# A graph kernel's edge stage in chunks: each fetched once, TensorE takes two chunks at a time

**Profile.** How to read it: one execution, slowest core, us unless ns; L and a number is a source line. 1 busy time by engine, 2 the same in 40 slices (tenths; PEclk the granted TensorE clock), 3 DMA queues, 4 the chain that set the end, 5 groups by cost and what they waited for, 6 DMA issues and landing times.

```text
span 1602.2 us, 29550 instructions
## 1 busy us (share of the span) xinstructions
PE 1486.2 (93%) x9056; PEld 829.8 (52%) x9056; DVE 992.9 (62%) x1868; ACT 769.3 (48%) x1671; POOL 806.9 (50%) x779
## 2 busy tenths in 40 slices
PE   6959999999999999889999997999999999989995
PEld 3437767777777777534444472333333333335553
DVE  7526889889889988843000042777777777773215
ACT  3316767777767777333002010555555555553312
POOL 2227888777777777230000002777777777760000
PEclk9978999999999999889999998999999999999998
DMA  6877777777778778601000015888888888870001
GB/s 226 257 205 224 219 217 229 221 216 228 224 218 227 220 233 237 251 1 66 1 0 0 0 59 127 254 258 251 250 250 250 237 237 238 238 201 1 0 0 64
DMA packets 153210, 273.74 MB, mean 171 GB/s; under 512 B 66250, under 2 KB 93282, under 8 KB 152352
## 3 DMA queue, kind: packets, MB, share of 16 engines
q0 software_dynamic: 56784, 188.63, 39.8%
q1 hardware_dynamic: 95776, 82.49, 17.7%
q10 hardware_dynamic: 496, 0.74, 0.1%
HBM read 255.55 MB, written 18.92 MB: 171 GB/s over the span
## 4 chain that ended last, share of the span: by engine, by line
PE 68%; DMA 18%; DVE 6%; issue 3%; POOL 2%; ACT 2%; SPq 1%; ACTq 0%; DVEq 0%; POOLq 0%
DMA rows<-x_tab,src_idx 9%; PE ps L1582 8%; DMA gat<-xl_tab,src_idx 8%; PE ps L1598 8%; PE ps L1489 7%; PE ps L1614 6%; PE ps L1623 6%; PE ps L1437 6%; PE ps L1445 5%; PE ps L1460 5%; PE ps L1681 4%; PE ps L1661 4%; PE ps L1424 3%; DVE rows L1233 2%; PE ps L1605 1%
## 5 line engine op out<-in xcount | busy, mean ns | idle before, releaser
L521 POOL DMA_INDIRECT gat<-xl_tab,src_idx x352 | 416.8, 1184 | 175.9 <-DMA xl_tab<-xl_sb 55.3
L558 POOL DMA_INDIRECT rows<-x_tab,src_idx x352 | 333.3, 947 | 113.5 <-issue 57.8
L752 ACT ACTIVATE rows<-rows 128x512 f32<-128x512 f32 x352 | 221.9, 630 | 208.1 <-DVE rows L1233 205.9
L1233 DVE TENSOR_TENSOR rows<-rows,ps 128x512 f32<-128x512 f32 x352 | 237.4, 685 | 114.7 <-DMA rows<-x_tab,src_idx 70.4
L639 ACT ACTIVATE zr<-ps 128x512 f32<-128x512 f32 x352 | 199.9, 596 | 106.1 <-PE ps L1445 105.4
L1088 DVE TENSOR_TENSOR gat<-gat 128x1024 f32<-128x1024 f32 x176 | 204.0, 1220 | 56.5 <-ACT gat L657 56.5
L1623 PE MATMUL ps<-rows,onehot 128*64 128x256 f32 x1408 | 203.6, 399 | 27.8 <-ACT rows L752 26.4
L1437 PE MATMUL ps<-ident_r,gat_r 128*128 128x128 f32 x1408 | 182.2, 250 | 44.1 <-DMA gat<-xl_tab,src_idx 43.9
L1614 PE MATMUL ps<-We,eaT 64*128 64x512 f32 x704 | 200.6, 647 | 0.0
L1437 PEld LDWEIGHTS ps<-ident_r,gat_r 128*128 128x128 f32 x1408 | 154.8, 146 | 71.9 <-issue 32.6
L1623 PEld LDWEIGHTS ps<-rows,onehot 128*64 128x64 f32 x1408 | 79.6, 136 | 206.4 <-DVE onehot L1209 90.2
(11 more groups left out here) (279 smaller groups left out, 1748.4 us busy)
## 6 DMA issues: line engine op xcount, KB each, us to landing
rel_all<-rel_tab SPq DMA_DIRECT2D x176, 128.0 KB
ea_g<-ea_pad SPq DMA_DIRECT2D x176, 64.0 KB
ea_pad<-in_edge_attr_dram SPq DMA_DIRECT2D x10, 1000.0 KB, 6.7
gat<-xl_tab,src_idx POOLq DMA_INDIRECT x352, 4.1
rows<-x_tab,src_idx POOLq DMA_INDIRECT x352, 3.9
W_sb<-in_L_gnn_W_dram SPq DMA_DIRECT2D x4, 1024.0 KB, 14.1
W_sb<-in_L_gnn_W_dram SPq DMA_DIRECT2D x16, 256.0 KB, 5.2
pen<-pen_tab SPq DMA_DIRECT2D x176, 8.0 KB
```

The costliest lines, as they stand in the source:

```text
L521: g.indirect_dma_start(out=gat[:, ring_of(i, u), :], out_offset=None, in_=xl_tab[:, :], in_offset=bass.IndirectOffsetOnAxis(ap=src_idx[:, ...
L558: g.indirect_dma_start(out=rows2[:, t % RING, :], out_offset=None, in_=x2_tab[:, :], in_offset=bass.IndirectOffsetOnAxis(ap=src_idx[:, t:t ...
L752: a.activation(rows2[:, t % RING, :], rows2[:, t % RING, :], ACT.Relu).then_inc(S["m2_ready"], 1)
L1233: v.tensor_tensor(rows2[:, t % RING, :], rows2[:, t % RING, :], ps[:, pr_bank[t % 4], :], ALU.add).then_inc(S["t_ready"], 1)
```

**Starting point.**

| | before |
|---|---|
| median of three runs | 1602.46 us |
| profiled execution, its own time | 1604.02 us |
| span of the profile | 1602.2 us |
| mean granted TensorE clock | 0.964 |
| PE, DVE, ACT, POOL busy in the span | 93%, 62%, 48%, 50% |
| window 988 to 1432 us: PE, DVE, ACT, POOL busy | 417.44, 327.57, 239.15, 331.08 us |
| the same window: DMA share, rate | 0.84, 243 GB/s |

**Reference program.**

```python
edge_index = jnp.stack([src, dst])                      # 40000 edges, dst sorted
x = _layernorm(x + L0(x, edge_index, ...))              # attention layer and feed-forward
# L1, the layer of the edge stage:
msg = relu(x[src] + edge_attr_64 @ W_e + b_e)           # [40000, 512]
aggr = segment_sum(msg, dst, num_segments=1250)
h = (1.0 + eps) * x + aggr
h = silu(batchnorm(h @ V1 + c1))                        # 512 -> 1024
h = silu(batchnorm(h @ V2 + c2))                        # 1024 -> 512
x = _layernorm(x + h)
```

**Patch.** The gathers, the additions and the projections now run over the 313 tiles of the 157 chunks, each once; the 176 steps pick their chunk's place in a ring of 25 chunks by a table computed in the setup (`place_i`). The rectification writes to a separate ring of four steps (`msg`) in place of the ring of gathered rows. On TensorE two chunks are turned, four tiles projected, and then two steps summed. The edge features are read from the input itself, and the padded copy is gone. The source lists are put into the layout of chunks once more, by two loads, four transposes and a copy. The accumulator moves to another place in memory and is loaded at once when all rows are ready, and `V2` is loaded after the accumulator has been turned.

```diff
@@ -34,7 +34,9 @@
 RING_A = 3 * BT
-RING = 24
+RC = 25
+MSG = 4
+TE = (E + P - 1) // P
 LEAD = 6
...
@@ -222,17 +221,22 @@
 
-        rd = [z_xr]
-        acc2 = put(rd, "acc2", [P, NW, SB])
+        rd = [z_xr + FC * F1 * 4 + 1024]
         ea_g = put(rd, "ea_g", [P, 4, 2 * ED])
         eaT = put(rd, "eaT", [P, 2, P])
         We2 = put(rd, "We2", [P, D])
-        assert rd[0] <= z_xr + FC * F1 * 4
-        onehot2 = view(z_xr + FC * F1 * 4 + 8 * D, "onehot2", [P, 4, 2, WD])
-        rows2 = view(z_gat, "rows2", [P, RING, D])
-        assert RING * D * 4 <= z_xr - z_gat
+        onehot2 = put(rd, "onehot2", [P, 4, 2, WD])
+        assert rd[0] <= z_zr
+        rows2 = view(z_hT, "rows2", [P, RC, 2, D])
+        assert z_hT + RC * 2 * D * 4 <= z_xr + FC * F1 * 4
+        msg = view(z_zr + NT * D * 4, "msg", [P, MSG, 2, D])
+        assert MSG * 2 <= NT
+        src_rows_i = view(z_gat + (F1 // P + 4) * D * 4, "src_rows_i", [P, 2, CE], I32)
+        src_rows = view(z_gat + (F1 // P + 4) * D * 4 + 8 * CE, "src_rows", [P, 2, CE])
         V1_sb = view(z_hid, "V1_sb", [P, FC, F2])
         V2_sb = view(z_hid + FC * F2 * 4, "V2_sb", [P, F2 // P, D])
+        acc2 = view(z_hid + FC * F2 * 4, "acc2", [P, NW, SB])
+        assert z_hid + FC * F2 * 4 + NW * SB * 4 <= 229344
         uT = view(z_gat, "uT", [P, F2 // P, NP])
...
@@ -315,11 +318,6 @@
 
-            def copy_edges(t):
-                part = slice(t * E // NT, (t + 1) * E // NT)
-                sp.dma_start(ea_pad[part, :].rearrange("(a b) c -> a (b c)", a=32),
-                             ea[part, :].rearrange("(a b) c -> a (b c)", a=32)).then_inc(S["ea_pad_in"], 16)
-
             def store_left(t):
...
@@ -341,7 +339,6 @@
                 move_right(t)
-                copy_edges(t)
                 if t == NT - 3:
...
@@ -384,6 +380,11 @@
 
+            for b in range(2):
+                n = min(P, NC - b * P)
+                sp.dma_start(src_rows_i[0:n, b, :], src_pad[b * P * CE:(b * P + n) * CE].rearrange("(c e) -> c e", e=CE)
+                             ).then_inc(S["src_rows_in"], 16)
+
             def store_table(t0, t1):
...
@@ -393,14 +394,15 @@
                 sp.dma_start(We2[half * ED:(half + 1) * ED, :], W_e[:, :]).then_inc(S["we_in"], 16)
-            sp.wait_ge(S["ea_pad_in"], 16 * NT)
-            sp.wait_ge(S["pad_in"], 5 * 16)
-            def edge_features(G):
-                if G >= 4:
-                    sp.wait_ge(S["ea_p"], G - 3)
-                s = sp.value_load(off_i[0:1, G:G + 1], min_val=0, max_val=EP - CE)
-                sp.dma_start(ea_g[:, G % 4, :].rearrange("p (k c) -> p k c", k=2),
-                             ea_pad[bass.ds(s, CE), :].rearrange("(k p) c -> p k c", p=P)).then_inc(ea_in[G % 4], 16)
+
+            def edge_features(c):
+                if c >= 4:
+                    sp.wait_ge(S["ea_p"], c - 3)
+                if c < NC - 1:
+                    sp.dma_start(ea_g[:, c % 4, :].rearrange("p (k c) -> p k c", k=2),
+                                 ea[c * CE:(c + 1) * CE, :].rearrange("(k p) c -> p k c", p=P)).then_inc(ea_in[c % 4], 16)
+                else:
+                    sp.dma_start(ea_g[0:E - c * CE, c % 4, 0:ED], ea[c * CE:E, :]).then_inc(ea_in[c % 4], 16)
 
...
@@ -410,21 +412,17 @@
                 edge_features(G)
-            sp.wait_ge(S["scl_ready"], 1)
-            by_window(0, NT - 2)
             store_table(NT - 2, NT)
-            for t in range(NT - 2, NT):
-                sp.wait_ge(S["scl_ready"], t - NT + 4)
-                by_window(t, t + 1)
-            sp.wait_ge(S["u_ready"], NT)
-            for G in range(4, NG):
-                edge_features(G)
-                if G % 8 == 0 and G // 8 <= FC:
-                    c = G // 8 - 1
-                    sp.dma_start(V1_sb[:, c, :], V1[c * P:(c + 1) * P, :]).then_inc(S["v_in"], 16)
-                if G % 8 == 0 and FC < G // 8 <= FC + F2 // P:
-                    c = G // 8 - 1 - FC
-                    sp.dma_start(V2_sb[:, c, :], V2[c * P:(c + 1) * P, :]).then_inc(S["v2_in"], 16)
+            sp.wait_ge(S["scl_ready"], 3)
+            by_window(0, NT)
+            for c in range(4, NC):
+                edge_features(c)
+                if c % 8 == 0 and c // 8 <= FC:
+                    b = c // 8 - 1
+                    sp.dma_start(V1_sb[:, b, :], V1[b * P:(b + 1) * P, :]).then_inc(S["v_in"], 16)
+            sp.wait_ge(S["hh_p"], 2 * (NW // 4))
+            for b in range(F2 // P):
+                sp.dma_start(V2_sb[:, b, :], V2[b * P:(b + 1) * P, :]).then_inc(S["v2_in"], 16)
 
...
@@ -549,16 +546,17 @@
             pool.sem_inc(S["gate"], 1)
-            for t in range(T):
-                if t >= RING:
-                    pool.wait_ge(S["ag2_done"], t - RING + 1)
+            pool.wait_ge(S["src2_ready"], 1)
+            for t in range(TE):
+                if t % 2 == 0 and t // 2 >= RC:
+                    pool.wait_ge(S["m2_ready"], 2 * (t // 2 - RC + NW))
                 if t >= LEAD:
                     pool.wait_ge(S["t_ready"], t - LEAD + 1)
                     pool.sem_inc(S["gate"], 1)
                 g.indirect_dma_start(
-                    out=rows2[:, t % RING, :], out_offset=None, in_=x2_tab[:, :],
+                    out=rows2[:, t // 2 % RC, t % 2, :], out_offset=None, in_=x2_tab[:, :],
                     in_offset=bass.IndirectOffsetOnAxis(ap=src_idx[:, t:t + 1], axis=0),
-                ).then_inc(gath[t % RING], 16)
+                ).then_inc(gath[t % RING_A], 16)
 
...
@@ -585,10 +583,9 @@
                           dst.rearrange("(p f) -> p f", p=16)).then_inc(S["pad_in"], 16)
-            act.wait_ge(S["cst"], 4)
+            act.wait_ge(S["cst"], 3)
             act.dma_start(dst_pad[E:EP].rearrange("(p f) -> p f", p=4), pads_i[:]).then_inc(S["pad_in"], 16)
             act.dma_start(src_pad[E:EP].rearrange("(p f) -> p f", p=4), padz_i[:]).then_inc(S["pad_in"], 16)
-            act.dma_start(ea_pad[E:EP, :].rearrange("(p f) c -> p (f c)", p=PADP), padz[:]).then_inc(S["pad_in"], 16)
 
...
@@ -741,21 +738,26 @@
             def edge_T(G):
-                act.wait_ge(S["ea_p"], G + 1)
-                need(act, S["tw_done"], 2 * (G - 2) + 2)
-                a.copy(eaT[:, G % 2, :], ps[:, 6, 0:P]).then_inc(S["ea_ready"], 1)
+                act.wait_ge(S["ea_p"], min(G + 2, NC))
+                need(act, S["tw_done"], 2 * G)
+                n = min(2, NC - G)
+                a.copy(eaT[:, 0:n, :], ps[:, 6, 0:n * P].rearrange("p (g c) -> p g c", g=n)).then_inc(S["ea_ready"], 1)
 
             edge_T(0)
-            edge_T(1)
-            def rectify_rows(t):
-                act.wait_ge(S["t_ready"], t + 1)
-                a.activation(rows2[:, t % RING, :], rows2[:, t % RING, :], ACT.Relu).then_inc(S["m2_ready"], 1)
-
-            for G in range(NG):
-                rectify_rows(2 * G)
-                if G + 2 < NG:
-                    edge_T(G + 2)
-                rectify_rows(2 * G + 1)
+
+            def rectify_rows(g, k, w):
+                act.wait_ge(S["t_ready"], min(2 * g + k + 1, TE))
+                need(act, S["ag2_done"], 2 * (g - MSG) + k + 1)
+                a.activation(msg[:, g % MSG, k, :].unsqueeze(1), rows2[:, bass.ds(w, 1), k, :], ACT.Relu).then_inc(S["m2_ready"], 1)
+
+            act.wait_ge(S["acc2_in"], 4 * 16)
+            act.wait_ge(S["tab_ready"], 3)
+            for g in range(NG):
+                w = act.value_load(place_i[0:1, g:g + 1], min_val=0, max_val=RC - 1)
+                rectify_rows(g, 0, w)
+                if g % 2 == 0 and g + 2 < NC:
+                    edge_T(g + 2)
+                rectify_rows(g, 1, w)
 
...
@@ -862,7 +864,11 @@
                 dve.wait_ge(S["row_p"], 1)
-                v.tensor_scalar(off_i[:], ps[0:1, 7, NG:2 * NG], float(CE), None, ALU.mult).then_inc(S["tab_ready"], 1)
+                chunks = ps[0:1, 7, NG:2 * NG]
+                link(v.tensor_scalar(slotf[:], chunks, float(RC), None, ALU.is_ge))
+                for m in range(2, NC // RC + 1):
+                    link(v.scalar_tensor_tensor(slotf[:], chunks, float(m * RC), slotf[:], ALU.is_ge, ALU.add))
+                v.scalar_tensor_tensor(place_i[:], slotf[:], -float(RC), chunks, ALU.mult, ALU.add).then_inc(S["tab_ready"], 1)
                 v.tensor_copy(win_i[:], ps[0:1, 7, 0:NG]).then_inc(S["tab_ready"], 1)
...
@@ -1202,7 +1208,13 @@
 
+            dve.wait_ge(S["src_rows_in"], 32)
+            v.tensor_copy(src_rows[:, 0, :], src_rows_i[:, 0, :])
+            v.tensor_copy(src_rows[0:NC - P, 1, :], src_rows_i[0:NC - P, 1, :]).then_inc(S["src_rows_f"], 1)
             layer1_rows(0, NT - 2)
+            dve.wait_ge(S["src_cols"], 1)
+            v.tensor_copy(src_idx[:, 0:2 * NC].rearrange("p (c k) -> p k c", k=2),
+                          ps[:, 0, 0:2 * NC].rearrange("p (k c) -> p k c", k=2)).then_inc(S["src2_ready"], 1)
 
...
@@ -1216,7 +1228,7 @@
                 else:
-                    dve.wait_ge(S["acc2_in"], 12 * 16)
```

(79 more changed lines are left out.)

**Predicted.** The prediction took GpSimd's gathers to bound the edge stage: 1602 - 21 (49 saved less 28 at the end) + 4 for the accumulator load - 4 in the setup = 1581 us, 1583 us with lost overlap, range 1564 to 1601 us.

**After the run.** Change in run time: -1.2%.

The changed kernel takes 1584.03 us (median of five runs, 1579.59 to 1587.8 us) against 1602.46 us before: 0.9882 of the time, 95% interval 0.9847 to 0.9917. In the second series of runs it took 1589.09 us beside 1602.59 us, 0.9905 (0.9883 to 0.9926). So it is 13 to 18 us faster.

What follows compares the result with a forecast made beforehand.

Steps and rivals of the forecast that it cites:

- GpSimd, not TensorE, bounds the edge stage, and 39 gathers fewer take off 49 us: Edge stage: GpSimd's gathers, 1.26 us each, set the pace; 313 instead of 352 take 49 us off.
- 20 steps are left when the last tile is there, bound by ScalarE at 1.4 us each, 28 us: End of the edge stage: 20 summing steps remain after the last gather, two ScalarE rectifications each, adding 28 us.
- Loading the whole accumulator ahead of the first rectification costs 4 us: Start of the edge stage: loading 2.6 MB beside the first gathers, ahead of the first rectification, adds 4 us.
- Removing the copies in the setup brings 4 us: Setup: 20 MB of copy traffic goes away, so the last table store gets shorter, saving 4 us.
- TensorE's two chunks at a time bring nothing, since they lie under GpSimd's pace: Edge stage, TensorE: drain saved and an exposed copy wait of about half a microsecond both lie under GpSimd's 2.51 us.
- Some lost overlap, 2 us: Allowance on the whole sum: lost overlap moves the forecast from 1581 to 1583 us.
- The later loads of V2 hide behind the first product of the closing part: Closing part: V2 is loaded later, but hidden behind the first product, with no time added.
- The feared case: Edge stage: exposed copy and bunched projections lift a step to 2.7 us, 31 us more, 1614 us; slower given 0.07.

Runs made afterwards that it cites:

- the short load: Changed kernel with one of ten tiles of rows loaded into the accumulator, the other nine tenths copied by ScalarE from node rows: 1572.72 us, ratio 0.9807.

**Why the prediction was right in the whole and wrong in four of its sizes.**

The main cause of the measured gain is that GpSimd starts 313 gathers in the edge stage instead of 352. It started one every 1.25 us (0.95 us busy, 0.30 us to the next), and before the change the gathers filled the stage: 441.7 us of its 448.8 us lie between the first and the last of 352. With 39 gathers put back into the changed kernel, into a tile that nobody reads, the kernel took 1632.0 us in place of 1584.03 and 1589.09 us, and the stage grew by 45.7 to 48.6 us, where 39 x 1.25 us are 48.8 us. The extra gathers move data too, 42 us at the stage's 243 GB/s (an estimate), and no run separates the two costs; but the kernel before started gathers at the same 1.25 us while the DMA engines moved 155 GB/s and while they moved 270 GB/s. A smaller part of the gain, 7 to 7.5 us, comes from the setup.

The forecast was 1583 us, and 1584.03 us was measured, 18 us less than before (13.5 us less in a second series, 1589.09 against 1602.59 us). Step by step:

- **GpSimd, not TensorE, bounds the edge stage, and 39 gathers fewer take off 49 us.** Right: the spacing before was 441.72 / 351 = 1.26 us, and 39 of these are 49.1 us. TensorE, 94% busy in the stage, needed 2.34 us (2.33 us in the forecast) for a step in which two gathers took 2.5 us. The Trainium skill, "Perfetto Trace Analysis", section "DMA Instruction — SWDGE (GPSIMD)", says that the profiler ends such an instruction when its descriptors are generated and not when the data has moved. The trace agrees: the rows last 0.95 us, and the data lands 3.9 us after the issue (median).
- **20 steps are left when the last tile is there, bound by ScalarE at 1.4 us each, 28 us.** The count and the engine were right, and the size was wrong. The 20 steps took 20.84 us, 1.04 us each, since ScalarE started a rectification every 0.52 us. The 0.68 us that the prediction took as its pace was the distance of two rectifications, at 1228.00 and 1228.68 us before the change, with ScalarE's copy of a turned chunk (0.25 us) between them. When the last tile is there no such copies are left. ScalarE set the pace by little: TensorE alone took 0.98 us for the sums of a step. The time from the last gather to the end of the stage grew from 7.1 to 27.1 us, so the term was 20 us. The Trainium skill, "ScalarE: Activation LUTs", section "What ACT_TABLE_LOAD costs", gives 186 ns + 0.833 ns per element for an activation with immediate operands, and 93 ns of overlap back to back. As an estimate by this page of the Trainium skill that is 186 + 427 - 93 = 520 ns for 512 elements, and the trace agrees with 0.52 us.
- **Loading the whole accumulator ahead of the first rectification costs 4 us.** This step failed: it costs 12.4 us (15.4 us against a second execution of the same kernel). The load stands with 18.61 us on the chain that ended last. With nine tenths of it replaced by a copy on ScalarE the kernel took 1572.72 us, and the time from the first to the last gather fell from 409.31 to 396.92 us. The prediction gave 4 us without a working and did not follow what stands behind the wait: the gathers wait for additions, the additions for projections, and TensorE's projections waited 25.56 us for ScalarE's copy of the turned chunks, which in ScalarE's order comes behind the first rectification. Ahead of the eleventh gather alone GpSimd stood idle for 8.64 us, and it never made that up.
- **Removing the copies in the setup brings 4 us.** It brought 7 to 7.5 us. With the copies put back the first gather of the attention stage moved from 99.65 to 106.66 us, and it was at 107.17 us before the change. The last store of the first layer's table took 2.33 us on the chain instead of 8.54 us, and 7.59 us with the copies put back.
- **TensorE's two chunks at a time bring nothing, since they lie under GpSimd's pace.** Right: with one chunk at a time again the kernel took 1585.98 us and the stage 435.88 us. A pair of steps takes TensorE 4.69 us, as two steps took before; the wait for ScalarE's copy, 0.46 us in each pair, eats what the batching saves. Turning the next chunks ahead of the sums removed that wait, but projections then waited for additions instead, a pair took 5.04 us or more, and the kernel took 1594.25 us.
- **Some lost overlap, 2 us.** With the short load the gathers still ran 396.92 / 312 = 1.272 us apart and not 1.258 us, which is 4.3 us over the stage. Some of it is the batching's: in the steady part the gathers lost 5.2 us with two chunks at a time and 2.9 us with one.
- **The later loads of V2 hide behind the first product of the closing part.** Right: from the end of the edge stage to the end of the kernel it is 161.1 us before and 161.5 us after.

With the measured sizes the sum is -49.1 + 20.0 + 12.4 + 4.3 - 7.5 = -19.9 us, and -18.4 us was measured between the medians (-13.5 us in the second series). That the forecast of -19 us came so close is luck, since its errors cancel: the tail was taken 8 us too long and the setup 3.5 us too small a gain, and against these stand 8.4 us too little for the load and 2.3 us for the overlap. The feared case, a step stretched to 2.7 us by the exposed copy and the bunched projections, did not come: they cost TensorE time that it had, 4.69 us of the 5.0 us that four gathers take. The margin is small, as the order with a pair of 5.04 us shows.

**What to carry to other kernels.**

Count the instructions of the engine that issues indirect gathers, and set their fixed spacing against the period of the busiest engine: an engine at 93% busy with a period of 2.34 us was not the limit beside two gathers at 1.25 us, and taking two chunks at a time on it brought nothing. Work taken off the pacing engine is not all won; look for what then runs alone at the end of the stage (here 20 us of the 49) and for any new wait at its start, since this stage, paced by GpSimd, never made up what it lost there (here 12 us). When an instruction gets a new wait, look at what its engine has in order behind it: here a copy that other engines needed and that did not need the wait. Whether moving that copy ahead of the wait wins the 12 us was not tried. Take an engine's own pace from rows between which it does nothing else and waits for nothing.

**What the runs showed that was not expected.**

- An activation of 128x512 on ScalarE shows as 0.63 us alone, but 40 in a row took 20.91 us, 0.52 us each.
- The load of the accumulator, four transfers of 640 KB issued beside the first gathers, landed after a median of 12.5 us, where before the change four of 512 KB, issued before any gather ran, took 8.3 us. The load also delayed the gathers' data: the first addition came 8.4 us after the first gather's start instead of 4.1 us before the change (988.27 - 979.87 and 996.40 - 992.26), and 4.0 us with nine tenths of the load taken away (984.34 - 980.32).
- The part between the first attention gather and the first edge gather took 880.22 and 894.13 us in two profiled executions of one and the same kernel. All of the difference lies in the attention stage (543.93 and 557.88 us from its first gather to one and the same VectorE instruction at its end); behind it the two agree within 0.1 us. A pair of single traces can therefore differ by more than many changes bring, and only marks within one stage tell them apart. In the slower execution the granted TensorE clock from 400 to 500 us was 0.91 of full speed, against 0.97 in the other; whether that is the cause is not shown.
